# Attention over edges: the 0/1 selection made by ScalarE as max(0, 1 - (i - d)^2), two steps ahead, in place of VectorE's comparison

### What is the reference?

```python
q_att = jnp.einsum('nhd,rhde->rnhe', q, relation_att)
v_msg = jnp.einsum('nhd,rhde->rnhe', v, relation_msg)
aw_q_edge = q_att[etype, col_idx]
msg_edge = v_msg[etype, row_idx]
score = jnp.sum(aw_q_edge * k[row_idx], axis=-1) * (relation_pri[etype] / SQRT_DK)
m = jax.ops.segment_max(score, col_idx, num_segments=n)
ex = jnp.exp(score - m[col_idx])
alpha = ex / jax.ops.segment_sum(ex, col_idx, num_segments=n)[col_idx]
agg = jax.ops.segment_sum(alpha[..., None] * msg_edge, col_idx, num_segments=n)
```

### What does the change do?

ScalarE makes `sel` in place of VectorE. With i the column of the window and d the edge's destination in it, both whole numbers, (i - d)^2 is 0 where they are equal and at least 1 elsewhere, so max(0, 1 - (i - d)^2) is 1 or 0. The square takes one instruction for each block, with d as its bias, and the positive part one for all four; d comes from a small buffer, filled for two steps at once. ScalarE makes the selection of step u + 2 at the end of its step u; VectorE made that of step u + 1 at the beginning of its step u. PE's transposes wait for a count of ScalarE's own semaphore.

```diff
--- before.py
+++ after.py
@@ -1347,10 +1347,11 @@
         same, pen = sb("same", [BT * HEADS, P + 1]), sb("pen", [BT * HEADS, P + 1])
         fwd, seg, shifted, ex, total = (sb(n, [BT * HEADS, P]) for n in ("fwd", "seg", "shifted", "ex", "total"))
         share = sb("share", [P, BT * HEADS])
+        apart, near, one = sb("apart", [P, 4, P]), sb("near", [P, 8]), sb("one", [P, 1])
         names = ("up", "zeroed", "idx_ready", "sel_ready", "turned", "selT_ready", "q_done", "prod_done", "red_done", "score_t", "s_step",
-                 "ex_done", "alpha_t", "alpha_ready", "msg_done", "agg_done", "win_done", "w_step", "stat_step", "share_done")
+                 "ex_done", "alpha_t", "alpha_ready", "msg_done", "agg_done", "win_done", "w_step", "stat_step", "share_done", "near_step", "apart_step")
         (up, zeroed, idx_ready, sel_ready, turned, selT_ready, q_done, prod_done, red_done, score_t, s_step,
-         ex_done, alpha_t, alpha_ready, msg_done, agg_done, win_done, w_step, stat_step, share_done) = (s.sem("c_" + n) for n in names)
+         ex_done, alpha_t, alpha_ready, msg_done, agg_done, win_done, w_step, stat_step, share_done, near_step, apart_step) = (s.sem("c_" + n) for n in names)
         row_in = [s.sem(f"c_row_in{u}") for u in range(QUADS)]
         q_in = [s.sem(f"c_q_in{k}") for k in range(8)]
         key_in = [s.sem(f"c_key_in{k}") for k in range(2)]
@@ -1417,7 +1418,7 @@
                     sp.dma_start(q_win[:, slot, :], q_dram[bass.ds(regs[0][slot], P), :]).then_inc(q_in[slot], 16)
 
             regs = [None]
-            sp.wait_ge(up, 3)
+            sp.wait_ge(up, 4)
             sp.dma_start(agg_dram[0:NPAD].rearrange("(p t) n -> p t n", p=P), aggT[:, 0, 0:D].unsqueeze(1).to_broadcast([P, NT, D])).then_inc(zeroed, 16)
             for u in range(QUADS):
                 windows(0, u, "first")
@@ -1432,6 +1433,20 @@
                 wait(act, turned, j * QUADS + (u + 1))
                 wait(act, q_done, j * (QUADS * 2) + (2 * u - 2))
                 act.copy(selT[:, u % 2], t_bank[:, :].rearrange("p (k n) -> p k n", k=4)).then_inc(selT_ready, 1)
+
+            def select(j, u):
+
+                wait(act, agg_done, j * (QUADS * 2) + (2 * (u - QUADS + 1)))
+                if u % 2 == 0:
+                    wait(act, apart_step, j * (QUADS * 5) + u * 5)
+                    act.copy(near[:, :], s.dst_rel[:, bass.ds(j * (QUADS * 4) + u * 4, 8)]).then_inc(near_step, 1)
+                    wait(act, near_step, j * (QUADS // 2) + (u // 2 + 1))
+                wait(act, apart_step, j * (QUADS * 5) + u * 5)
+                for k in range(4):
+                    at = u % 2 * 4 + k
+                    act.activation(apart[:, k, :], s.iota_row[:, :], ACT.Square, scale=-1.0, bias=near[:, at:at + 1]).then_inc(apart_step, 1)
+                wait(act, apart_step, j * (QUADS * 5) + (u * 5 + 4))
+                act.activation(sel[:, u], apart[:, :, :], ACT.Relu, scale=-1.0, bias=one[:, :]).then_inc(apart_step, 1)
 
             def stage_idx(j, u):
 
@@ -1485,19 +1500,22 @@
                         exponent(j, u)
                     if u % 4 == 1:
                         keep_sums(j, u)
+                if part != "tail" and (part != "final" or u < QUADS - 2):
+                    if u >= QUADS - 2:
+                        select(j + 1, u + 2 - QUADS)
+                    else:
+                        select(j, u + 2)
 
             base, last = [], []
             act.copy(idx[:, :], s.rel_idx[:, 0:QUADS * 4]).then_inc(idx_ready, 4)
+            act.wait_ge(up, 1)
+            select(0, 0)
+            select(0, 1)
             turn_selection(0, 0)
             every_step(act, step)
 
         @block.vector
         def _(dve):
-            def select(j, u):
-                wait(dve, agg_done, j * (QUADS * 2) + (2 * (u - QUADS + 1)))
-                dve.tensor_tensor(sel[:, u], s.iota_row[:, :].unsqueeze(1).to_broadcast([P, 4, P]),
-                                  s.dst_rel[:, bass.ds(j * (QUADS * 4) + u * 4, 4)].unsqueeze(2).to_broadcast([P, 4, P]), ALU.is_equal).then_inc(sel_ready, 1)
-
             def weigh(j, u):
 
                 slot, k = (u - BEHIND) % QUADS, (u - BEHIND) // 4
@@ -1562,11 +1580,6 @@
                 dve.tensor_tensor(alpha[:, k % 2, :], s_bank[:, P:P + n], share[:, :], ALU.mult).then_inc(alpha_ready, 1)
 
             def step(j, u, part):
-                if has_next(u, part):
-                    if u == QUADS - 1:
-                        select(j + 1, 0)
-                    else:
-                        select(j, u + 1)
                 if has_batch(u, part) and u % 4 == 2:
                     divide(j, u)
                 if has_messages(u, part):
@@ -1579,17 +1592,18 @@
                 if part != "tail":
                     multiply(j, u)
 
+            dve.memset(one[:, :], 1.0).then_inc(up, 1)
+            dve.wait_ge(up, 1)
             dve.memset(same[:, 0:1], 0.0).then_inc(up, 1)
             dve.memset(same[:, P:P + 1], 0.0).then_inc(up, 1)
-            select(0, 0)
             dve.memset(aggT[:, :, :], 0.0).then_inc(up, 1)
-            dve.wait_ge(up, 3)
+            dve.wait_ge(up, 4)
             every_step(dve, step)
 
         @block.tensor
         def _(pe):
             def turn(j, u):
-                wait(pe, sel_ready, j * QUADS + (u + 1))
+                wait(pe, apart_step, j * (QUADS * 5) + (u * 5 + 5))
                 wait(pe, selT_ready, j * QUADS + u)
                 for k in range(4):
                     i = pe.transpose(t_bank[:, k * P:(k + 1) * P], sel[:, u, k, :], s.ident[:, :])
```

### What did one profiled run look like?

One profiled execution on the slowest core, in us unless ns is written; L12 is line 12 of the kernel. 1 busy time (PEld: TensorE's weight loads), 2 busy tenths in 40 slices (PEclk: granted clock), 3 DMA queues, 4 the chain that ended last, 5 costly groups with the idle time before them and its releaser, 6 DMA issues. The chain is left out here.

```text
span 4650.6 us, 45625 instructions
## 1 busy us (share of the span) xinstructions
PE 3997.5 (86%) x13957; PEld 2390.4 (51%) x13957; DVE 1490.2 (32%) x3449; ACT 900.6 (19%) x2541; POOL 936.9 (20%) x913
## 2 busy tenths in 40 slices
PE   6669989999999999999998899799968888756693
PEld 3434444555555555545554677555536666624362
DVE  6662011011101101110113433422229898746004
ACT  2100011000100000010002233222224444401121
POOL 4777720000000000000000000000026777500203
PEclk8889999999999999999998899799989999967797
DMA  6795233333233323323332000134468888612232
GB/s 238 262 269 165 62 61 101 104 98 98 77 108 99 99 89 99 99 68 101 106 107 71 1 0 0 39 114 131 131 214 266 283 282 283 212 46 84 72 107 77
DMA packets 364043, 572.08 MB, mean 123 GB/s; under 512 B 70226, under 2 KB 315211, under 8 KB 360670
## 3 DMA queue, kind: packets, MB, share of 16 engines
q1 hardware_dynamic: 258578, 401.29, 26.7%
q0 software_dynamic: 53312, 116.35, 8.2%
q10 hardware_dynamic: 52033, 52.89, 3.9%
HBM read 453.59 MB, written 117.04 MB: 123 GB/s over the span
## 5 line engine op out<-in xcount | busy, mean ns | idle before, releaser
L1393 POOL DMA_INDIRECT c_rows<-kv_dram,c_idx x416 | 447.6, 1076 | 2978.1 <-ACT c_idx L1490 2832.5
L783 PE MATMUL bank<-a_ring,hr 128*128 128x448 f32 (+1 forms) x2100 | 815.5, 550 | 80.8 <-DMA a_ring<-a_dram 77.9
L783 PEld LDWEIGHTS bank<-a_ring,hr 128*128 128x128 f32 (+1 forms) x2100 | 403.6, 194 | 486.5 <-issue 471.7
L697 DVE SCALAR_TENSOR_TENSOR g_scratch<-bank,b_hh,g_scratch 128x448 f32<-128x448 f32 x70 | 47.8, 683 | 1601.6 <-PE bank L808 1601.6
L783 PE MATMUL bank<-a_ring,x 128*128 128x448 f32 (+1 forms) x1400 | 533.8, 542 | 2.9 <-ACT x L490 2.9
L421 POOL DMA_INDIRECT a_dram<-wt,addr x416 | 410.8, 987 | 195.5 <-issue 114.4
L783 PEld LDWEIGHTS bank<-a_ring,x 128*128 128x128 f32 (+1 forms) x1400 | 265.0, 190 | 267.4 <-issue 263.5
L808 PE MATMUL bank<-hT,w_hh 128*128 128x448 f32 x840 | 350.6, 540 | 2.9 <-DVE g_scratch L701 2.9
L1617 PE MATMUL bank<-c_sel,c_msg 128*128 128x128 f32 x1664 | 225.0, 291 | 65.1 <-DVE c_msg L1509 63.3
L1298 PE MATMUL bank<-wqkv,x_tile 128*125 128x512 f32 (+1 forms) x800 | 266.7, 492 | 14.0 <-ACT x_tile L1253 11.1
L1617 PEld LDWEIGHTS bank<-c_sel,c_msg 128*128 128x128 f32 x1664 | 205.0, 201 | 88.5 <-issue 54.3
(11 more groups left out here) (333 smaller groups left out, 4548.5 us busy)
## 6 DMA issues: line engine op xcount, KB each, us to landing
a_ring<-a_dram SPq DMA_DIRECT2D x140, 1120.0 KB, 5.3
c_q_win<-q_dram SPq DMA_DIRECT2D x416, 128.0 KB
kv_dram<-tab SPq DMA_DIRECT2D x25, 1792.0 KB
a_dram<-zero_row SPq DMA_DIRECT2D x7, 5600.0 KB, 19.6
a_ring<-a_dram ACTq DMA_DIRECT2D x35, 1120.0 KB, 9.8
said<-kw_dram SPq DMA_DIRECT2D x37, 512.0 KB
x_w<-in_L_ffn_w_dram SPq DMA_DIRECT2D x16, 1024.0 KB
g_scratch<-kw_dram SPq DMA_DIRECT2D x19, 512.0 KB, 7.3
```

The costliest lines, as they stand in the source:

```text
L783: mm = pe.matmul(agg_bank[n % 2][f][:, 0:CH], hr[l % 2][0:m, t, f * P:(f + 1) * P], ring[0:m, (n * KGS + g) % AG, t % KG, :], start=(t == ...
L1393: pool.indirect_dma_start(out=rows[:, u, k, :], out_offset=None, in_=kv_dram, in_offset=bass.IndirectOffsetOnAxis(ap=idx[:, u * 4 + k:u * ...
```

### How long did it take before?

| | us |
|---|---|
| median of three runs (4648.36 to 4665.45) | 4663.48 |
| the profiled execution | 4652.38 |
| its span | 4650.6 |
| GpSimd's first and last gather start at | 3445.2, 4037.4 |

### Faster or slower?

Run time went up by 2.6%.

| kernel | us, median | against before, of the same session |
|---|---|---|
| before | 4658.90 (4648.36 to 4665.45) | |
| changed | 4781.67 (4777.62 to 4783.29) | 1.0265 (1.0253 to 1.0278) |

The change makes the kernel 123 us slower. The page of the changed kernel: the span, the busy times, and the DMA queue that brings instructions (packets, MB, share).

What follows compares the result with a forecast made beforehand. A ring of waits through ScalarE was to bound the attention loop: 0.66 + 1.35 + 1.90 + 1.75 us plus about 0.13, 5.8 against 5.57. That adds 23 us, slips perhaps 5, giving 4690 us, range 4655 to 4740.

Steps and rivals of the forecast that it cites:

- The comparison taken off VectorE gains nothing by itself: Attention loop: removing VectorE's 54 comparisons of 688 ns per 300 us gains about nothing, since the loop does not wait for VectorE.
- The ring through ScalarE becomes the pace, not GpSimd: Attention loop: transposes, message matmuls, window writes and selection wait on each other, 5.8 us a step against GpSimd's 5.57.
- The selection costs 1.75 us, the ring 5.8 us in all, 28 us over the loop: ScalarE's selection adds 1.75 us a step; the longer period costs 23 us over some 100 steps, slips perhaps 5.
- The other terms of the ring: Per attention step: PE's transposes 0.66 us, message matmuls until ScalarE's writes 1.35, window writes 1.90.
- Late messages: Attention loop: slips where a late message multiply meets the ring add perhaps 5 us.
- Left out of the sum: the branch back: ScalarE's loop in the attention stage: the prediction has no term for a stall at its branch back.
- The other way: Attention loop: squares overlap better, GpSimd keeps the pace, gathers fall from 1085 to about 1035 ns, 0.2 us a step, 4643 us.

### Why the prediction missed

The prediction was 4690 us with 4655 to 4740 as its range; the changed kernel took 4781.67. The 123 us have two causes. The main one, about 69 us, is where the selection stands: on ScalarE behind the window writes, in a ring of waits that every step has to go round: PE's transposes of the selection, its message matmuls, ScalarE's window writes, ScalarE's next selection, and PE's transposes again. With ScalarE's loop written out, moving the squares alone out of that place took 79 us away. The other, about 55 us, is that the selection makes ScalarE's loop so long that ScalarE stalls at each branch back while instructions arrive, and the ring has no idle time to make up for it; writing the loop out took these 55 us away.

- **The comparison taken off VectorE gains nothing by itself.** Not contradicted. VectorE was not what the loop waited for. With the squares ahead of the window writes and ScalarE's loop written out, the gathers took 1025 ns in place of 1085 and the kernel was 9 us faster than before; whether that comes from the comparison or from the loop written out is open, as the kernel before with its loop written out was not run.
- **The ring through ScalarE becomes the pace, not GpSimd.** Right. With all instructions kept and only the small copy and the squares moved ahead of the window writes, the written-out kernel went from 4726.65 to 4648.11 us; GpSimd's wait for messages fell from 62.1 to 12.2 us in 300. This shows that it is the work on the ring that counts, and not the amount of work in all.
- **The selection costs 1.75 us, the ring 5.8 us in all, 28 us over the loop.** The term of the selection was mis-sized. The prediction took 0.85 us for four squares and 0.585 us for the ReLU, from an exponential and a copy that have no bias operand; the trace has 1.28 and 0.72. With its waits the selection takes 2.03 us, and 2.26 in steps that make the small copy, so the term is 0.4 us short in each step. The other terms of the ring came out near, in steps with neither late messages nor a lower clock: 0.49 to 0.60 us up to the message matmuls (0.66 in the sum), 1.18 to 1.41 to the first write (1.35), 1.9 for the writes (1.90). Late messages, for which the prediction had 5 us in all, and matmuls at the lower clock, for which it had nothing, make about one step in four longer still. With ScalarE's loop written out a step took 6.38 us in the mean, not 5.8, and the kernel 69 us more than before, not 28. With squares of one column, 0.42 us shorter for four, 34 us came back.
- **Left out of the sum: the branch back.** This step put the time outside the range: without it, with ScalarE's loop written out, the kernel took 4726.65 us. The prediction priced ScalarE's added work and put its added instructions at nothing. At each of five turns looked at, ScalarE stood 3.9 to 5.0 us, and the instruction queue moved four to five more packets a turn than before; PE then waited 2.2 to 3.3 us for it. In one turn the granted clock was 0.63 for 4.6 us behind that, and sixteen matmuls took 3.11 us and not 1.95. Writing ScalarE's loop out, with all its work kept, gave back 55 us. The kernel before with nothing but eighty semaphore increments added to a turn had the same stall, but only 8 us of cost, since ScalarE had slack. With the loop kept and the squares ahead of the writes, which brings the ring just to GpSimd's pace, the stalls cost 48 us.
- **The other way: the ring stays under GpSimd's 5.57 us, the gathers fall to 1035 ns, a step gets 0.2 us shorter, 4643 us.** This was the way named as the strongest against the forecast. The kernel with ScalarE's loop written out and the squares ahead of the window writes took 4648.11, but that this is so near is in part luck. Its gathers fell further, to 1025 ns, yet GpSimd waited 12.2 us in 300 for messages, and a step got only 0.04 us shorter, 5.53 us. The gain was 9 us and not 20, and it took another order and a loop without a branch.

The Trainium skill bears on both misses. Its page "ScalarE: Activation LUTs", section "What ACT_TABLE_LOAD costs", gives an activation with a per-partition bias as about 280 ns plus 0.833 ns for each column, with 93 ns of overlap between neighbours. Four squares would by that be an estimated 1.27 us and the ReLU 0.71; the trace agrees, with 1.28 and 0.72. The Trainium skill's page "Runtime: NRT & Kernel Launch", section "Instruction fetch mechanics", says that a taken branch whose target is not in the two pages held forces a fetch before execution goes on. The trace agrees in direction: the kernel before with only the increments added to ScalarE's loop got 49 more packets and the stall. Which instructions were held at a branch is seen in no run.

### What carries over to other kernels?

An operation moved to an idle engine is only free if it stands where that engine waits anyway: write down the ring of waits that it joins, and put into it what needs the late data and nothing else. Here the squares needed only inputs and the ReLU alone needed the buffer that the sums release, so splitting them was worth 79 us with ScalarE's loop written out, and 84 with the loop kept (the ratio to before fell from 1.0265 to 1.0084). And count what a move adds to the instruction list of an engine's loop: here a loop that had grown stalled for 4 to 5 us at each branch back, which cost 0.7 us a turn where ScalarE had slack and 4.4 to 5.0 us where it closed the ring.

### What was not expected of the hardware?

- A loop of ScalarE lengthened by 80 semaphore increments a turn stalled for up to 5.4 us at its branch back, with 49 more instruction packets over the loop.
- A square of one column took 290 ns, one of 128 columns 391 to 397 ns, so most of such a small activation is its fixed part.
- Behind two idle stretches of PE, of 3.31 and 3.25 us, the granted clock was 0.63 over the next 4.6 us. That this idle time lowered it is not shown: sixteen message matmuls took 3.58 us in a step of the changed kernel without a stall, and also in the kernel before.
- GpSimd's gathers took 1085 ns on average beside VectorE's comparison and 1025 ns without it (the kernel with the squares ahead and ScalarE's loop written out), at nearly the same pace of the loop. That the comparison itself holds them up was not tested apart.
